# One kernel of attention and FFN layers: the last attention steps and the last FFN as one program, and a new order of the first part's calls

## The chip, the core and the metric

The kernel runs on one core of a Trainium2 chip. Its engines are TensorE (PE; its weight loads are PEld), VectorE (DVE), ScalarE (ACT), GpSimd (POOL) and SyncE (SP, which here issues DMAs). Each works through its own list of instructions in order, and they wait for each other on semaphores. The metric is device time in microseconds (us) of one execution.

## The reference, cut to what matters

```python
# x (8,256,256), ctx (8,64,256); everything float32
x = x + xattn0(layernorm(x), ctx, mask)          # one head: softmax(x ctx^T / 16) ctx
x = x + ffn0(layernorm(x), mxfp4(up), up_b, mxfp4(down), down_b)   # 256 -> 1024 -> 256, gelu
x = x + xattn1(layernorm(x), ctx, wq, wk, wv, wo, wk_ctx, wv_ctx, q_norm_w, k_norm_w)
        # 16 query heads, 4 key/value heads of 128, rms_norm and rope on q and k,
        # keys = 64 of the context and 256 of x (causal), then @ wo
x = x + ffn1(layernorm(x), int5(w_fc), int5(w_proj))   # h = relu(x @ w_fc.T); (h * h) @ w_proj.T

def int5(w):     # per block of 64 inputs, QMAX = 15
    base = max(abs(w)) / QMAX
    for s in linspace(0.4, 1.0, 16):          # the search
        scale = base * s
        err = sum((clip(round(w / scale), -QMAX, QMAX) * scale - w) ** 2)
        # the scale with the least err is kept (the first of equals)
    return clip(round(w / best), -QMAX, QMAX) * best
```

## The kernel before

Float32 products are made of three bf16 or fp16 products: each operand is held as a high part and a rest (`_hi`, `_lo`). The high part is made by ACT from PSUM, the rest by DVE, and PE runs hi*hi, hi*lo and lo*hi.

The program has three blocks one after the other, with a barrier of all engines between them.

`block_ab` is the first attention, the first FFN and the preparation of the second attention's weights and context keys. Its work is cut into some 40 kinds of small calls (`turn(n, b)`: transpose the normed rows of batch b for layer n; `score`, `mask`, `exps`, `probs`, `turn_probs`, `readout`: the attention of batch a; `up`, `gelu`, `gelu_high`, `gelu_low`, `down`: the FFN by batch and quarter; `fp4_*`: the mxfp4 rounding of a weight chunk; `piece_high`, `piece_rest`, `piece_low`: splitting one piece of a weight; `ctx_*`, `kt_*`: the context's keys and values). For each engine the order of these calls is written out as a list.

The search for int5 scales (`Search`) has 16 trials of 8 units of 128x512 weights. A unit is four instructions, in turn on ACT (`round`, line 98), DVE (`distance`, line 105), ACT (`square`, line 112) and DVE (`total`, line 118). Trials 0 to 7 are spread over `block_ab`, 8 to 15 over `block_c` as `find_*` 0 to 63.

`block_c` is the second attention: 64 steps p, 8 batches x 8 pairs of heads, in one loop over s with a software pipeline: in round s PE runs `project_kv(s+7)`, `turn_q(s+6)`, `score(s+4, 0)`, `finish(s-1)`, `values(s+1)`, `project_q(s+8)`, `score(s+4, 1)`, and the other engines what belongs to them, and one unit of the search (`find_*(s)`, s from 0 to 63). POOL makes the bias of each head (`biases`), without which ACT's `exps` can't start. The probabilities' hi and lo parts (`parts`, made by ACT's `highs` and DVE's `rests`) are transposed by DMAs that SP issues (`move`), and then used by `values`. Three PSUM banks `p_s` hold the scores of three heads in turn. When all projections are done (the round s = 60), SP loads the raw float32 weights `w_fc` and `w_proj` in two DMAs of 1 MB, in its queue between two transposes. After the loop DVE picks the scale of each block (`find.choose`, lines 128 to 132).

`block_d` is the second FFN, over 4 groups of 4 tiles of 128 rows. Beforehand and during group 0 the weights are made, in 8 chunks (order `MADE`): DVE scales, rounds (two instructions) and rescales (lines 2451 to 2455), POOL subtracts and adds (2430, 2432), PE transposes (2317), ACT and DVE split into hi and lo (2380, 2462). A group is, for each of 8 k: `up` (6 matmuls of 512 columns, line 2328), `Relu` on ACT (2399), the square (ACT in group 0, DVE later), hi on ACT (2409), rest on DVE (2496) and `down` (12 matmuls of 256 columns, line 2341), which stands two k behind `up`.

Of the kernel before, what the change touches and what calls it, by code (L numbers as in the profile page):

```python
# [17 lines left out]
P = 128  # L18
F32 = mybir.dt.float32
# [12 lines left out]
F = 1024  # L32
# [102 lines left out]
def block_ab(nc, dr, sb):  # L135

    with ExitStack() as ctx:
# [52 lines left out]
        def quarter(i):  # L190
# [35 lines left out]
        piece_hi, piece_out, piece_lo, minus_set, turn_out, ctxT_out = (sem(x) for x in (  # L226
            "piece_hi", "piece_out", "piece_lo", "minus_set", "turn_out", "ctxT_out"))
# [13 lines left out]
        up_out, gelu_done, gelu_out, gelu_hi, down_out, ffn_added, bias_added = (sem(x) for x in (  # L241
            "up_out", "gelu_done", "gelu_out", "gelu_hi", "down_out", "ffn_added", "bias_added"))
# [101 lines left out]
        def _(pe):  # L344
# [73 lines left out]
            def gelu_rest(b, j):  # L418
                pe.wait_ge(gelu_hi, 4 * b + j + 1)
                pe.wait_ge(minus_set, 1)  # L420
                nc.tensor.matmul(p_h[j % 2][:], minus[:], gT_hi[:, 2 * j:2 * j + 2, :], start=False, stop=True,
                                 skip_group_check=True).then_inc(gelu_out, 1)

# [68 lines left out]
            def turn_rest(b):  # L492
                pe.wait_ge(turn_hi[0], b + 1)
                pe.wait_ge(minus_set, 1)
                nc.tensor.matmul(p_t[b % 2][:], minus[:], aT_hi[:, b % 2], start=False, stop=True,
                                 skip_group_check=True).then_inc(turn_out, 1)

            def ctx_rest_t(h):
                pe.wait_ge(ctxT_hi_done, h + 1)
                pe.wait_ge(minus_set, 1)  # L500
                nc.tensor.matmul(p_t[h][:].rearrange("p h s -> p (h s)"), minus[:], sb["ctxT_hi"][:, h], start=False,
                                 stop=True, skip_group_check=True).then_inc(ctxT_out, 1)

# [12 lines left out]
            score(0)  # L516
            turn(0, 2)
# [4 lines left out]
            fp4_unturn(0, 0)  # L522
            turn(0, 3)
            fp4_unturn(0, 1)
            fp4_turn(1, 0)
            score(1)
            turn(0, 4)
            fp4_turn(1, 1)
            score(2)
            turn(0, 5)  # L530
            score(3)
# [3 lines left out]
            turn_probs(0)  # L535
            piece_rest(7)
            fp4_unturn(1, 0)
            readout(0)
            fp4_unturn(1, 1)
            fp4_turn(2, 0)  # L540
            score(4)
            turn(0, 6)
            fp4_turn(2, 1)
            turn_probs(1)
# [2092 lines left out]
```

## Time and profile before

| | us |
|---|---|
| median of 3 runs | 900.82 (899.53 to 904.87) |
| the profiled execution: time | 903.7 |
| the profiled execution: span | 901.5 |
| first instruction of the last FFN on DVE | 770.43 |
| end of PE's last matmul | 896.85 |

| engine | busy us | share |
|---|---|---|
| PE | 730.7 | 81% |
| DVE | 790.3 | 88% |
| ACT | 716.2 | 79% |
| POOL | 433.2 | 48% |

The three blocks lie at 0 to 256.5 us (`block_ab`), 256.5 to 770.4 (`block_c`) and 770.4 to the end (`block_d`). Busy shares over the whole span say little here, because each block has stretches with another limit: read them by stage. Where two instructions follow each other without a gap, the time from one's start to the next's start is what it costs its engine, and is a little less than the duration shown.

### The profile page before, as it was taken

The numbers are of one execution on the slowest core, as the hardware profiler recorded it, in microseconds if no ns is written. First come the engines' busy times: TensorE is split into PE (matmuls) and PEld (weight loads), VectorE is DVE, ScalarE is ACT, GpSimd is POOL, SyncE is SP. The second block draws the span as 40 slices with busy tenths as digits, with TensorE's granted clock in tenths as the row PEclk, the third lists the DMA queues.
The fourth block names the chain that finished last, engine by engine and source line by source line (L and its number), as shares of the span: only waits on it lengthen the run. The fifth ranks groups of instructions, "written<-read, shape, count | busy, mean of one in ns | idle before, by whom it ended". The sixth has DMA issues, their size and how long they took to land. (4 is left out here: it accounts for less than half of the span.)

```text
span 901.5 us, 19517 instructions
## 1 busy us (share of the span) xinstructions
PE 730.7 (81%) x5980; PEld 522.0 (58%) x5980; DVE 790.3 (88%) x1826; ACT 716.2 (79%) x2233; POOL 433.2 (48%) x855
## 2 busy tenths in 40 slices
PE   2774796589537899999999999999999866357997
PEld 2432574445314677777777777777777645235665
DVE  4799889888976899999999999999999958977664
ACT  2562799999936999999999999999999966234442
POOL 5632550264417666666666666666666610452000
PEclk9595896999758999999999999999999979579999
DMA  9412000011040554544544545444444572000001
GB/s 253 153 47 94 1 1 1 1 41 55 0 93 19 81 86 80 81 84 82 84 88 81 90 81 81 81 81 80 83 81 83 87 160 55 0 1 14 12 24 48
DMA packets 171206, 59.67 MB, mean 66 GB/s; under 512 B 155488, under 2 KB 169056, under 8 KB 170848
## 3 DMA queue, kind: packets, MB, share of 16 engines
q1 hardware_dynamic: 168176, 55.68, 31.4%
q10 hardware_dynamic: 2928, 2.75, 1.1%
q8 instruction: 49, 0.80, 0.4%
q14 instruction: 53, 0.43, 0.2%
HBM read 16.46 MB, written 2.10 MB: 21 GB/s over the span
## 5 line engine op out<-in xcount | busy, mean ns | idle before, releaser
L1947 ACT ACTIVATE c_p_s<-c_p_s,c_nbias,c_qrms 128x192 f32<-128x192 f32 (+1 forms) x256 | 213.4, 1121 | 0.5 <-POOL c_nbias L2065 0.5
L1947 ACT ACTIVATION_READ_ACCUMULATOR c_p_s<-c_p_s,c_nbias,c_qrms 128x1 f32 x256 | 171.0, 786 | 0.0
L1960 ACT ACTIVATE c_parts<-c_p_s,c_rinv 128x192 bf16<-128x192 f32 (+1 forms) x256 | 164.7, 1051 | 6.5 <-DMA c_pT<-c_parts 6.4
L112 ACT ACTIVATE off<-off,back 128x512 f32<-128x512 f32 x128 | 131.1, 1046 | 1.7 <-DVE off L105 1.6
L98 ACT ACTIVATE near<-mag,fifteen 128x512 uint8<-128x512 f32 x128 | 130.6, 1043 | 0.0
L1919 ACT ACTIVATE c_junk<-c_p_q 128x128 bf16<-128x128 f32 x256 | 105.1, 870 | 21.0 <-PE c_p_q L1801 21.0
L2140 DVE SCALAR_TENSOR_TENSOR c_parts<-c_p_s,c_rinv,c_parts 128x192 bf16<-128x192 f32 (+1 forms) x256 | 110.7, 474 | 6.8 <-ACT c_parts L1960 6.8
L2122 DVE TENSOR_REDUCE c_smax<-c_p_s 128x1 f32<-128x192 f32 (+1 forms) x256 | 95.1, 411 | 8.2 <-PE c_p_s L1850 8.2
L1850 PE MATMUL c_p_s<-c_kT,c_qT_hi 128*128 128x128 bf16 (+1 forms) x512 | 101.0, 248 | 0.0
L2065 POOL TENSOR_TENSOR c_nbias<-c_smax,c_qrms 128x2 f32<-128x2 f32 x128 | 25.2, 197 | 157.7 <-DVE c_smax L2122 157.7
L1919 ACT ACTIVATION_READ_ACCUMULATOR c_junk<-c_p_q 128x1 f32 x256 | 99.1, 798 | 0.0
L105 DVE SCALAR_TENSOR_TENSOR off<-mag,near 128x512 f32<-128x512 f32 x128 | 87.2, 691 | 2.8 <-ACT near L98 2.7
L118 DVE TENSOR_REDUCE err<-off 128x8 f32<-128x512 f32 x128 | 84.5, 670 | 3.6 <-ACT off L112 3.5
L2000 POOL TENSOR_TENSOR c_rot<-c_rc,c_rs 128x512 f32<-128x512 f32 x64 | 81.2, 1269 | 3.8 <-DVE c_rs L2089 3.8
L1970 ACT CAST vf_hi<-c_p_o 128x512 bf16<-128x512 f32 x64 | 74.9, 1170 | 5.5 <-PE c_p_o L1879 5.5
L2017 POOL TENSOR_TENSOR c_rms<-c_mean,neghalf 128x5 f32<-128x5 f32 x64 | 75.7, 1183 | 0.1
L1938 ACT CAST c_qT_hi<-c_p_xq 128x512 bf16<-128x512 f32 x64 | 74.5, 1164 | 1.0 <-PE c_p_xq L1830 1.0
L1897 PE MATMUL c_p_y<-wo_hi,vf_hi 128*128 128x256 bf16 x256 | 69.8, 273 | 0.1
L1897 PE MATMUL c_p_y<-wo_hi,vf_lo 128*128 128x256 bf16 x256 | 69.8, 273 | 0.0
L1897 PE MATMUL c_p_y<-wo_lo,vf_hi 128*128 128x256 bf16 x256 | 69.8, 273 | 0.0
L1848 PE MATMUL c_p_s<-kcT_hi,c_qT_hi 128*128 128x64 bf16 x256 | 49.6, 194 | 18.9 <-DVE c_parts L2140 11.6
L1850 PE MATMUL c_p_s<-c_kT,c_qT_lo 128*128 128x128 bf16 (+1 forms) x256 | 63.6, 248 | 0.0
(257 smaller groups left out, 2814.1 us busy)
## 6 DMA issues: line engine op xcount, KB each, us to landing
X<-in_x ACTq DMA_DIRECT2D x4, 512.0 KB, 11.5
a_stage_f<-in_wq SPq DMA_DIRECT2D x1, 2048.0 KB, 7.5
a_stage_f<-in_wo SPq DMA_DIRECT2D x1, 2048.0 KB, 8.4
c_pT<-c_parts SPq DMA_TRANSPOSE x128, 3.3
out<-X SPq DMA_DIRECT2D x8, 256.0 KB, 2.5
a_stage_f<-in_up SPq DMA_DIRECT2D x2, 512.0 KB, 8.9
a_stage_f<-in_down SPq DMA_DIRECT2D x2, 512.0 KB, 12.7
mag<-in_w_fc SPq DMA_DIRECT2D x1, 1024.0 KB, 15.1
```

The source lines that it names most:

```text
L98: self.nc.scalar.activation(self.near(n), self.mag(u), ACT.Relu, bias=self.sb["fifteen"][:, 0:1], scale=-float(INVERSES[self.first + b])). ...
L105: self.nc.vector.scalar_tensor_tensor(self.off(n), self.mag(u), -float(INVERSES[self.first + b]), self.near(n), ALU.mult, ALU.subtract).th ...
L112: self.nc.scalar.activation(self.off(n), self.off(n), ACT.Square, bias=self.sb["back"][:, x:x + 1], scale=float(SHRINKS[x])).then_inc(self ...
L118: self.nc.vector.tensor_reduce(self.sb["err"][:, self.first + b, u * self.CB:(u + 1) * self.CB], self.off(n).rearrange("p (a b) -> p a b", ...
L1850: last = nc.tensor.matmul(own, q[x], k[y], start=False, stop=m == 2, skip_group_check=True)
L1897: last = nc.tensor.matmul(p_y[:, t, :], o[x], w[y], start=j == 0 and i == 0 and t == 0 and n == 0, stop=h == NH - 1 and n == 2, skip_group ...
L1919: last = nc.scalar.activation(junk[:, r], p_q[:, r, :], ACT.Square, accum_out=ssq[:, t, r:r + 1])
L1947: last = nc.scalar.activation(s, s, ACT.Exp, bias=nbias[:, n % 4, t:t + 1], scale=qrms[:, 2 * j + i, t:t + 1], accum_out=rsum[:, n % 4, t: ...
L1960: last = nc.scalar.activation(parts[:, j % 2, i, at], p_s[n % 3][:, at], ACT.Copy, scale=rinv[:, n % 4, t:t + 1])
L2000: nc.gpsimd.tensor_tensor(rot[:, t, 0:REP], rc[:, 0:REP], rs[:, 0:REP], ALU.add).then_inc(q_rotated, 1)
L2122: last = nc.vector.tensor_reduce(smax[:, n % 4, t:t + 1], p_s[n % 3][:, OFF[t]:OFF[t] + ROW[t]], AX, ALU.max, negate=True)
L2140: last = nc.vector.scalar_tensor_tensor(parts[:, j % 2, i, ALL + OFF[t]:ALL + OFF[t] + ROW[t]], p_s[n % 3][:, at], rinv[:, n % 4, t:t + 1] ...
```

## The change

1. **One program for the end.** `block_c` and `block_d` become `block_cd`. The loop of rounds goes on as before up to s = 49 (`CUT = 50`). From there on the rest of the attention, the end of the search, the choice of scales, the making of the weights and the whole last FFN stand in one list of calls for each engine. There is no barrier between them. The tiles of the last FFN are laid over tiles that the attention has done with (its weights over `wq_hi` and `wq_lo`, `xn` over `wkv_hi`, `rect` and `sq` over `qT_hi`, the PSUM of the weight transposes over `p_q` and `p_xq`, of `up` over `p_s`, of `down` over `p_o` and `p_y`), with waits for the last use.
2. **The search begins eight rounds earlier** in that loop (`EARLY = 8`: `find_*(s + 8)`), so its unit 0 stands in round -8, and 58 to 63 in the list.
3. **Other engines and depths.** The two roundings of a weight chunk go from DVE to POOL (`deq_round`), and so does `normed`; `up` has three PSUM banks instead of two, and `gT_hi`, `gT_lo` four slots instead of two.
4. **The raw weights come in eight DMAs** of 256 KB, one between two transposes each, over the rounds 60 to 63, instead of two of 1 MB.
5. **The first part's order.** The lists of `block_ab` hold the same calls in another order on PE, ACT, DVE and POOL; three helpers that nothing called go.

```diff
-        FIRST, LAST = -8, STEPS + 3
+        FIRST, CUT = -8, 50
+        EARLY, LOADED = 8, STEPS - 4
...
-            for s in range(FIRST, LAST):
+            for s in range(FIRST, CUT):
                 highs(s + 3, 0)
                 turn_q(s + 6)
                 highs(s + 3, 1)
-                find_round(s)
+                find_round(s + EARLY)
...
+            def deq_round(q):
+                pool.wait_ge(deq_in, q + 1)
+                part(pool, deq_done, q - 1)
+                nc.gpsimd.tensor_scalar(tick[:, q % 2], unit[:, q % 2], MAGIC, MAGIC - QMAX, ALU.add, ALU.max
+                                        ).then_inc(deq_near, 1)
...
+            def w_change(q):
+                pool.wait_ge(deq_done, q + 1)
+                nc.gpsimd.tensor_tensor(change[:, q % 2], deq[:, q % 2], w_raw(q), ALU.subtract).then_inc(wq_done, 1)
...
+            def up(i, k):
+                n = FK * i + k
...
+                if n < 3:
+                    pe.wait_ge(rest_done, 2 * STEPS - 2 + n)
+                part(pe, rect_done, n - 2)
...
+            score(61, 1)
+            score(62, 0)
+            z_turn(0, 1)
+            finish(59)
+            w_turn(0)
+            score(62, 1)
+            values(60)
+            w_turn(1)
+            score(63, 0)
+            finish(60)
+            score(63, 1)
+            values(61)
+            up(0, 0)
+            w_turn(2)
+            finish(61)
+            up(0, 1)
+            values(62)
+            up(0, 2)
+            up(0, 3)
+            values(63)
+            w_turn(3)
+            finish(62)
+            finish(63)
+            w_turn(4)
+            down(0, 0)
...
-                if s + 3 == STEPS - 1:
-                    weights()
+                if 0 <= s - LOADED < NCH // 2:
+                    load(2 * (s - LOADED))
                 move(s - 1, 1)
+                if 0 <= s - LOADED < NCH // 2:
+                    load(2 * (s - LOADED) + 1)
```

POOL at the end of the attention and the start of the last FFN, before (`c_nbias` is the bias of a head, `d_moved` and `d_wq` the two steps of a weight chunk):

```order
790 L2065 TENSOR_TENSOR c_nbias<-c_smax,c_qrms 128x2 x6
791 L1712 UNCONDITIONAL_BRANCH
792 L2415 UNCONDITIONAL_BRANCH
793 L2422 TENSOR_SCALAR d_var<-d_mv 128x4
794 L2423 TENSOR_TENSOR d_rstd<-d_var,neghalf 128x4
795 L2430 TENSOR_TENSOR d_moved<-d_deq,xT_hi 128x512
796 L2432 TENSOR_TENSOR d_wq<-xT_hi,d_moved 128x512
```

and now (the roundings write `mag<-mag`, `w_change` is `off<-mag` and `err<-`):

```order
789 L2511 TENSOR_TENSOR c_nbias<-c_smax,c_qrms 128x2 x3
790 L2533 TENSOR_SCALAR mag<-mag 128x512
791 L2536 TENSOR_SCALAR mag<-mag 128x512
792 L2533 TENSOR_SCALAR mag<-mag 128x512
793 L2536 TENSOR_SCALAR mag<-mag 128x512
794 L2541 TENSOR_TENSOR off<-mag,xT_hi 128x512
795 L2544 TENSOR_TENSOR err<-xT_hi,off 128x512
796 L2511 TENSOR_TENSOR c_nbias<-c_smax,c_qrms 128x2
797 L2541 TENSOR_TENSOR off<-mag,xT_hi 128x512
798 L2544 TENSOR_TENSOR err<-xT_hi,off 128x512
799 L2511 TENSOR_TENSOR c_nbias<-c_smax,c_qrms 128x2 x2
```

The work on the first two chunks now stands between the biases of the last heads, instead of behind all of them and a barrier.

DVE at the choice of scales, before (`best`, `off` are the choice; `X` is the last addition of the attention; `d_stats` the first instruction of the last FFN):

```order
1438 L2152 TENSOR_TENSOR X<-c_p_y,X 128x512
1439 L118 TENSOR_REDUCE err<-off 128x8
1440 L128 TENSOR_REDUCE best<-err 128x64
1441 L129 TENSOR_TENSOR off<-err,best 128x1024
1442 L130 TENSOR_SCALAR off<-off 128x1024
1443 L131 TENSOR_TENSOR off<-off,shrinks 128x1024
1444 L132 TENSOR_REDUCE best<-off 128x64
1445 L1712 UNCONDITIONAL_BRANCH
1446 L2436 UNCONDITIONAL_BRANCH
1447 L2467 BN_STATS d_stats<-X 128x6 x4
```

and now (`c_rc`, `c_rs` are the rope of the last query projection, p = 63):

```order
1413 L2681 TENSOR_TENSOR c_rc<-c_p_q,cosw 128x512
1414 L2686 TENSOR_TENSOR c_rs<-c_p_q,sinw 128x512
1415 L3029 TENSOR_REDUCE best<-off 128x64
1416 L3035 TENSOR_TENSOR near<-base,best 128x64
1417 L3036 RECIPROCAL near<-near 128x64
1418 L2710 TENSOR_TENSOR c_qT_lo<-c_p_xq,c_qT_hi 128x4x128
1419 L2719 TENSOR_REDUCE c_smax<-c_p_s 128x1 x6
1420 L3049 TENSOR_TENSOR mag<-xT_hi,near 128x512
1421 L2755 TENSOR_TENSOR vf_lo<-c_p_o,vf_hi 128x512
```

The choice and the first weight chunk (line 3049) now stand ahead of the attention's last heads.

PE in the first part, after the same first 16 transposes, before (`a_p_s` is a score of the first attention, `a_p_h<-ctx_hi` a `piece_rest` of the context):

```order
4 L364 MATMUL a_p_t<-ident,wo_hi 128x128 x8
5 L378 MATMUL a_p_s<-ctxT_hi,wo_hi 128x64
6 L378 MATMUL a_p_s<-ctxT_lo,wo_hi 128x64
7 L378 MATMUL a_p_s<-ctxT_hi,wo_hi 128x64 x2
8 L378 MATMUL a_p_s<-ctxT_lo,wo_hi 128x64
```

and now:

```order
4 L364 MATMUL a_p_t<-ident,wo_hi 128x128 x8
5 L462 MATMUL a_p_h<-xT_lo,ident 64x512
6 L463 MATMUL a_p_h<-ctx_hi,a_minus 64x512
7 L462 MATMUL a_p_h<-xT_lo,ident 64x512
8 L463 MATMUL a_p_h<-ctx_hi,a_minus 64x512
```

The splitting of the context now stands ahead of the first scores; shifts of this size run through all the lists of the part.

## Rows read from the trace of the kernel before

**Rows 1.** Stretches of the span: length, busy us (instructions) by engine, clock, DMA share

```profile
core 0: us, PE busy (x) PEld busy (x) DVE busy (x) ACT busy (x) POOL busy (x), PEclk, DMA share, GB/s
0.00:256.50 256.50, 168.18 (x988) 108.28 (x988) 216.26 (x433) 193.33 (x416) 107.01 (x191) 0.81 0.18 57
256.50:304.00 47.50, 32.77 (x219) 20.30 (x220) 33.39 (x75) 26.71 (x121) 29.04 (x58) 0.81 0.40 70
304.00:669.80 365.80, 353.76 (x3408) 268.71 (x3407) 363.89 (x955) 365.09 (x1353) 232.45 (x501) 1.00 0.49 83
729.80:742.00 12.20, 4.81 (x29) 3.12 (x29) 3.18 (x8) 3.85 (x11) 0.20 (x1) 0.60 0.86 193
770.40:819.70 49.30, 26.67 (x139) 16.76 (x140) 43.10 (x76) 18.37 (x32) 26.07 (x20) 0.73 0.00 1
819.70:897.60 77.90, 71.60 (x502) 48.86 (x502) 46.63 (x86) 33.36 (x56) 3.11 (x4) 1.00 0.06 21
```

**Rows 2.** PE in one round of the attention (start us, us, line, operands)

```profile
669.84 0.27 PE L1801 MATMUL c_p_kv<-wkv_hi,xT_hi 128*128 128x256 bf16 x1
...
670.49 0.60 PE L1830 MATMUL c_p_xq<-ident,c_rot 128*128 128x128 f32 x4
670.93 0.19 PE L1848 MATMUL c_p_s<-kcT_hi,c_qT_hi 128*128 128x64 bf16 x1
...
671.71 0.27 PE L1897 MATMUL c_p_y<-wo_hi,vf_hi 128*128 128x256 bf16 x1
...
673.02 0.38 PE L1871 MATMUL c_p_o<-c_pT,c_v_hi 128*128 128x512 bf16 x1
...
674.65 0.38 PE L1801 MATMUL c_p_q<-wq_hi,xT_hi 128*128 128x512 bf16 x1
...
676.25 0.19 PE L1848 MATMUL c_p_s<-kcT_hi,c_qT_hi 128*128 128x64 bf16 x1
```

**Rows 3.** The chain of work that ended last, in the last FFN (start us, us, what)

```profile
819.69 1.47 PE d_p_y L2341 x12
821.16 1.29 PE d_p_h L2328 x6
...
838.88 0.87 PE d_p_t L2351 x8
...
895.35 1.50 PE d_p_y L2341 x12
```

**Rows 4.** DVE in a round of the attention

```profile
702.14 0.27 DVE L2084 TENSOR_TENSOR c_rc<-c_p_kv,cosw 128x128 f32<-128x128 f32 x1
...
702.72 0.74 DVE L2122 TENSOR_REDUCE c_smax<-c_p_s 128x1 f32<-128x192 f32 x2
...
704.14 0.88 DVE L2140 SCALAR_TENSOR_TENSOR c_parts<-c_p_s,c_rinv,c_parts 128x192 bf16<-128x192 f32 x2
704.93 0.68 DVE L2113 TENSOR_TENSOR c_qT_lo<-c_p_xq,c_qT_hi 128x512 bf16<-128x512 f32 x1
705.53 0.87 DVE L2140 SCALAR_TENSOR_TENSOR c_parts<-c_p_s,c_rinv,c_parts 128x192 bf16<-128x192 f32 x2
...
707.58 0.68 DVE L2158 TENSOR_TENSOR vf_lo<-c_p_o,vf_hi 128x512 bf16<-128x512 f32 x1
```

**Rows 5.** DVE from the attention's last addition into the last FFN

```profile
762.88 1.86 DVE L128 TENSOR_REDUCE best<-err 128x64 f32<-128x1024 f32 x1
...
770.43 1.41 DVE L2467 BATCH_NORM_STATS2 d_stats<-X 128x6 f32<-128x256 f32 x4 [0.54 <-PEq L1712]
```

**Rows 6.** POOL's groups of instructions (count; busy us, mean ns; idle before)

```profile
L2430 POOL TENSOR_TENSOR d_moved<-d_deq,xT_lo 128x512 f32<-128x512 f32 x4 | 6.2, 1561 | 8.4 <-DVE d_deq L2455 8.4
...
L1139 POOL TENSOR_SCALAR drop<-keep 128x512 f32<-128x512 f32 x1 | 0.6, 619 | 0.1
```

**Rows 7.** ACT and one wait in the attention's tail

```profile
737.27 0.84 ACT L1960 ACTIVATE c_parts<-c_p_s,c_rinv 128x192 bf16<-128x192 f32 x2 [6.40 <-DMA c_pT<-c_parts]
```

**Rows 8.** Longest of 13 waits of DVE, 0 to 256.5 us (total us, times, longest)

```profile
DVE valid L1322 <- POOL keep L1137: 6.4, 1, 6.4
```

More of the change, by code:

```diff
@@ L1909, in _ @@
                 score(s + 4, 1)
+            project_kv(57)
+            turn_q(56)
+            finish(49)
+            project_q(58)
+            score(54, 0)
+            project_kv(58)
+            turn_q(57)
+            values(51)
+            score(54, 1)
+            project_q(59)
+            score(55, 0)
+            values(52)
+            turn_q(58)
+            project_kv(59)
+            score(55, 1)
+            score(56, 0)
+            finish(50)
+            project_q(60)
+            score(56, 1)
@@ new lines, in _ @@
+            values(53)
+            turn_q(59)
+            score(57, 0)
+            finish(51)
+            finish(52)
+            score(57, 1)
+            project_kv(60)
+            values(54)
+            finish(53)
+            score(58, 0)
+            score(58, 1)
+            project_q(61)
+            turn_q(60)
+            project_kv(61)
+            values(55)
+            finish(54)
+            project_kv(62)
+            finish(55)
+            values(56)
+            project_q(62)
@@ new lines, in _ @@
+            score(59, 0)
+            project_kv(63)
+            score(59, 1)
+            project_q(63)
+            values(57)
+            turn_q(61)
+            finish(56)
+            turn_q(62)
+            score(60, 0)
+            values(58)
+            score(60, 1)
+            score(61, 0)
+            turn_q(63)
+            z_turn(0, 0)
+            finish(57)
+            values(59)
+            finish(58)
+            score(61, 1)
+            score(62, 0)
+            z_turn(0, 1)
@@ L1911, in _ @@
+            down(3, 6)
+            down(3, 7)
         @block.scalar
@@ L1992, in _ @@
+            g_high(3, 5)
+            g_high(3, 6)
+            g_high(3, 7)
         @block.gpsimd
@@ new lines, in _ @@
+            rope_q(62)
+            rope_k(63)
+            choose_far()
+            maxima(59, 0)
+            inverses(58, 1)
+            values(56)
+            turn_q(60)
+            maxima(59, 1)
+            choose_shrink()
+            inverses(59, 0)
+            values(57)
+            rests(58, 1)
+            rests(59, 0)
+            inverses(59, 1)
+            add(55)
+            turn_q(61)
+            rests(59, 1)
+            rope_q(63)
+            choose_first()
+            choose_step()
@@ new lines, in _ @@
+            turn_q(62)
+            maxima(60, 0)
+            maxima(60, 1)
+            maxima(61, 0)
+            deq_unit(0)
+            values(58)
+            turn_q(63)
+            inverses(60, 0)
+            inverses(60, 1)
+            deq_unit(1)
+            deq_scale(0)
+            rests(60, 0)
+            rests(60, 1)
+            values(59)
+            z_low(0, 0)
+            maxima(61, 1)
+            inverses(61, 0)
+            deq_scale(1)
+            rests(61, 0)
+            z_low(0, 1)
```

2220 lines of the change are left out of this document (1458 added, 762 removed).

## The prediction

> **What bounds the kernel now.** I read the stretches first, then the engines inside one stretch, then the chain that ended last. In the stretches [rows 1] the limit changes five times. In the first part DVE is busy 216.3 of 256.5 us and ACT 193.3. From 256.5 to 304, where the second attention's pipeline fills, nobody is full: ACT 26.7 of 47.5. From 304 to 669.8 PE is busy for 96.7% of the time and DVE and ACT for over 99%, so a round costs what it costs and nothing there can move. Then come the stretches that matter: 729.8 to 742, where PE does 4.8 us of work in 12.2 behind the raw weights' DMAs, and 770.4 to 819.7, where PE is busy 26.7 of 49.3 us at a mean clock of 0.73, because the last FFN's group 0 waits for its weights. Between them DVE alone chooses the scales, from 762.9 to 770.4, with everybody else waiting [rows 5]. From 819.7 on PE is the limit: the chain alternates `up` and `down` without a gap [rows 3].
>
> **Part one: the end as one program.** I add up PE's work from a point that both programs share: 669.84, where `project_kv(57)` opens round 50 [rows 2]. The same rows give PE's cost of each call, start to start: `project_kv` 0.65, `turn_q` 0.44, `score` 0.78, `finish` 1.31, `values` 1.63; `project_q` 1.30 (the 1.60 to the next row, less a gap of 0.30). Left of the attention are 7, 8, 20, 15, 13 and 6 of them: 4.6 + 3.5 + 15.6 + 19.7 + 21.2 + 7.8 = 72.4 us. The last FFN has 32 `up` of 1.29 and 32 `down` of 1.31 (rows 3; the 1.47 and 1.50 there are those behind a wait), 4 transposes of rows at 0.87 and 8 of weight chunks at half of that: 90.1. Together 162.5 us. PE's last matmul ended at 895.35 + 1.50 = 896.85 [rows 3], so 227.0 us were spent on it: 64.5 are waits and low clock. That is all that can be won here.
>
> How much comes back is set by when the weights can start, and that is DVE's. Its costs [rows 4]: a pair of `rests` 0.79, of `maxima` 0.74, anything of 128x512 0.60, rope of k 0.58, and 0.08 for a reciprocal, my estimate as the part of a small instruction that is left between large ones. Before the first chunk's `deq_unit(0)` its new list holds 14 `rests`, 15 `maxima`, 7 ropes of q (1.2) and of k, 7 `turn_q`, 8 `values`, 14 reciprocals, 6 and 7 of the search, an addition and the statistics (1.8): 54.9 us, and the choice, 7.8 with its last two. It reached round 50 at 671.1 (707.58 in these rows is `values(55)`; less five rounds of 7.3), so chunk 0 is scaled at 671.1 + 54.9 + 7.8 + 0.6 = 734.4. The choice thus costs nothing by itself any more only if DVE isn't the limit there; it is, so I count it in full.
>
> POOL then rounds chunk 0 and 1 (four instructions) and changes chunk 0 (two). No row shows that rounding on POOL. The bounds are 0.62, a 128x512 of one input, and 1.56, one of two inputs [rows 6]; I take 1.0, nearer to the first, which has the same operands. With 1.5 for each instruction of `w_change`: 734.4 + 4.0 + 3.0 = 741.4. PE stands at `w_turn(0)` after 59.1 us of work (all of the above but 3 scores, 4 `values`, 4 `finish`, plus 2 half transposes), at 728.9. So the new wait is **12.5 us**, and behind it in PE's list are `score(62, 1)` and the whole rest. From there 103.4 us of work are left: 844.8.
>
> Added to that: the waits inside the last three groups, which stay. From 819.69 to 896.85 there were 28 `down`, 25 `up` and 3 transposes, 71.6 us of work in 77.2, so 5.6. Then three short waits in the mixed stretch, about 6 us together, worked out from the list: `values(63)` behind its DMA 2.5, the first `down` behind the attention's last addition 0.6, the transposes of group 1 behind POOL's `normed(1)` 3. And a lower clock after the 12.5 us: in 770.4 to 819.7 it was 0.73 of 2.4 GHz, that is about half of the time at 1.2, and PE had been idle before. I take 4 us (bounds 0 and 10). End of PE: 844.8 + 5.6 + 6 + 4 = 860.4, against 896.85: **-36.5 us**. Bounds: -46.5 without the last two terms, -26 with 10 us more of waits.
>
> The chunks 3 to 7 I cost at nothing: at 5 us of POOL each, and 4 for `normed(1)`, the last is ready at about 778. From 741.4 to then PE has 14 us of the attention left and 24 of the FFN (17 calls and the transposes), together 38 for 37. If that cover is gone, see the first rival. The raw weights' eight DMAs I cost at nothing too (in before the two made ACT wait 6.4 us [rows 7]); the bound is the 7.4 us that PE lost there [rows 1].
>
> On moving elementwise work to POOL: a 128x512 of two inputs took 1.56 us there [rows 6] against 0.68 on DVE [rows 4], 2.3 times. The Trainium skill, GPSIMD Engine Reference, section Engine selection, speaks against this move: elementwise work belongs on VectorE, GpSimd is about twice as slow with two inputs, and about at line rate with one. By its last clause a rounding would take about the 0.68 of DVE, and the first `w_turn` would come 1.3 us earlier than in the sum; left on DVE, as the rule has it, the 16 roundings would lengthen DVE's list, which is what is late here.
>
> **Part two: the search eight rounds earlier.** Eight units less stand in the tail; that is in DVE's count above (6 and 7 instead of 14). They stand in the filling rounds instead: 8 times 1.2 us on ACT and on DVE, 9.6, where ACT has 20.8 us idle of 47.5 [rows 1]. Most of that idle time is at its beginning, and the last three filling rounds are nearly full, so I take +3 (bounds 0 and 9.6).
>
> **Part three: the first part's new order.** The same work. What it can win is DVE's waits, 36 us in 13 rows, of which the longest, 6.4, waits for the first data [rows 8] and a new order can't help; perhaps 25 are within reach, and a new order makes waits of its own. Without a reason to favour a place I take a quarter, **-6** (bounds -15 and +5).
>
> **Sum.** -36.5 + 3 - 6 = -39.5. The profiled execution took 903.7 with a span of 901.5, so I expect 864.2 for one like it; it lay 2.9 over the median of the runs, and on that median the forecast is 861.3.
>
> **Rivals.**
> *POOL is the bound of group 0.* If DVE and POOL hold each other up, each POOL instruction of a chunk takes about one DVE instruction more: 1.27 + 0.69 = 1.96, four a chunk, 7.8. In the trace `d_moved` has 1.56 as its mean where the shortest are about 1.27, which speaks for some of it. Eight chunks from 734.4 and 4 for `normed(1)` end at 801, the last is split at 803, PE then has 20 `up`, 28 `down` and 2 transposes left, 64.2 + 5.6, and the clock's 4: 877, so -20 instead of -36.5, and 878 in all. The Trainium skill, SBUF — State Buffer, section Who interferes with whom, describes this: the two share a port pair as an exclusive lock, when DVE reads two SBUF inputs and GpSimd reads SBUF.
> *The list fits better than I think.* No short waits and no low clock: -46.5; the first part at -15 and the filling for nothing: 839.
> *Little is left.* The lists fit so badly on the chip that heads and chunks take turns in waiting, about 900. For it speaks only that POOL's chunk work stands ahead of the biases of the last heads; but 12 such instructions of 1 to 1.5 are 15 us, and these are in the sum.
> *Slower: the eight raw loads.* SP's queue is in order, each load stands ahead of a transpose, and each transpose ahead of a `values`. If each of the eight stops PE as the pair did, 7.4 us [rows 1], that is 59, and 861 becomes 920. It decides from 39.5 / 8 = 4.9 us a load. Against it: each moves a quarter of the bytes of one of the pair, and PE has `up` calls to run meanwhile.
>
> **How the numbers follow.** Forecast 0.60, POOL 0.18, better fit 0.14, little left 0.04, slower 0.04. The point is 861. The range goes down to the better fit with some room, 836, and up to the POOL case with the first part's gain gone and a little of the filling, 886. About 1% is what a measurement of this kernel can tell from no change: faster 0.92, same 0.04, slower 0.04.
>
> **What would show it.** In the changed profile the first weight transposes of PE should stand near 740 less the shift of the earlier parts, with 10 to 15 us of PE's idle time before them, and the attention's last addition near 763. From about 780 PE should be busy nine tenths and more. If POOL is the bound, PE waits on the weight chunks until 800. The first part should end between 241 and 262 us. I am wrong above all if the choice of scales comes much later than 731, if transposes behind the loads take over 5 us, or if the first part's order does more than shuffle waits.

## The result

The changed kernel took **890.93 us** (median of four runs, 890.86 to 891.01), the kernel before 900.17 beside it. The ratio is 0.9886 with a 95% interval of 0.9852 to 0.9921, so it is faster by 9.2 us. The prediction was 861, with a range of 836 to 886: the direction is right, the gain is a quarter of the forecast, and the time lies 4.9 us above the range.

The profiled execution spans 889.1 us against 901.5. I divide it at the same two calls as the prediction did: the first `project_kv` of the second part (259.5 before, 258.4 after), and `project_kv(57)`, which opens round 50 (669.8 and 671.4). PE's last matmul ended at 896.8 and ends at 884.5. (The marks are the second matmul of each of these calls, 0.1 to 0.2 us behind its first. The profiled execution of before lay 3.5 us over the median of its runs, so the spans show 12.4 us where the medians show 9.2, and single stretches can be off by as much.)

| stretch | before | after | difference | predicted |
|---|---|---|---|---|
| first part | 259.5 | 258.4 | -1.1 | -6 |
| filling and rounds | 410.4 | 413.1 | +2.7 | +3 |
| from round 50 to PE's end | 226.9 | 213.0 | -13.9 | -36.5 |

So 22.6 of the 27 us that are missing are missing in the tail. The stretches of the changed kernel (columns as in [rows 1]):

```profile
core 0: us, PE busy (x) PEld busy (x) DVE busy (x) ACT busy (x) POOL busy (x), PEclk, DMA share, GB/s
0.00:257.00 257.00, 168.21 (x979) 111.00 (x989) 217.37 (x433) 193.01 (x417) 102.12 (x191) 0.85 0.18 57
257.00:306.00 49.00, 27.91 (x218) 18.20 (x223) 42.25 (x87) 35.05 (x135) 30.11 (x58) 0.90 0.39 68
306.00:671.40 365.40, 350.71 (x3356) 268.50 (x3405) 365.40 (x959) 365.40 (x1356) 231.06 (x501) 1.00 0.48 83
671.40:737.50 66.10, 56.15 (x511) 42.08 (x512) 62.39 (x154) 52.74 (x193) 44.74 (x83) 0.95 0.44 86
737.50:776.00 38.50, 30.80 (x252) 21.89 (x250) 27.59 (x59) 26.42 (x68) 32.69 (x26) 0.96 0.51 97
776.00:826.00 50.00, 34.87 (x200) 22.03 (x198) 25.27 (x52) 15.77 (x28) 40.47 (x29) 0.83 0.00 1
826.00:889.00 63.00, 57.08 (x410) 40.01 (x408) 36.04 (x55) 25.28 (x44) 5.20 (x4) 0.99 0.10 34
```

The filling now holds more DVE and ACT work, as meant: DVE is busy for 42.3 of 49 us (33.4 of 47.5 before) and ACT for 35.1 (26.7). The hole of [rows 1] at 770.4 is smaller but has not gone: from 776 to 826 PE is busy for 34.9 of 50 us, and the busiest engine there is POOL, 40.5 us. What fills it shows in POOL's groups between 730 and 812 (count; busy us, mean ns; idle before), which answer to [rows 6]:

```profile
L2533 POOL TENSOR_SCALAR mag<-mag 128x512 f32<-128x512 f32 x8 | 17.1, 2138 | 3.1 <-DVE mag L3049 2.6
L2536 POOL TENSOR_SCALAR mag<-mag 128x512 f32<-128x512 f32 x8 | 15.4, 1928 | 0.7
L2526 POOL TENSOR_SCALAR wkv_hi<-X,c_d_mv,c_d_rstd 128x256 f32<-128x256 f32 x8 | 10.3, 1298 | 0.1
L2544 POOL TENSOR_TENSOR err<-xT_hi,off 128x512 f32<-128x512 f32 x4 | 6.0, 1509 | 0.3
```

The first two lines are the two roundings of a chunk, 2.14 and 1.93 us on average. I had taken 1.0 for each, with 1.56 as the upper bound. The 16 of them are 32.5 us instead of 16. Who pays for that is in the waits of DVE in the same stretch (total us, times, longest):

```profile
DVE mag L3064 <- POOL mag L2536: 23.0, 8, 6.4
DVE wq_hi L3072 <- ACT wq_hi L2224: 1.6, 1, 1.6
```

DVE comes to its scaling (line 3064) eight times and waits each time, 23.0 us in all, and what stands behind it in its list waits too. The worst place is the attention's last `finish`. The chain that ended last, there (start us, us, what):

```profile
775.76 2.43 POOL mag L2533
...
778.27 1.94 POOL mag L2536
...
780.24 1.74 DVE mag L3064
781.98 0.60 DVE wq_lo L3072
782.58 0.61 DVE vf_lo L2755
...
783.24 2.76 PE c_p_y L1934 x12
```

PE waits 6.9 us here for DVE's `vf_lo`, the last step of `values(63)`:

```profile
783.24 0.40 PE L1934 MATMUL c_p_y<-wo_hi,vf_hi 128*128 128x256 bf16 x1 [6.86 <-DVE vf_lo L2755]
```

That step needed only ACT's cast, done at 775.3, but it stands behind the scaling of chunk 5 in DVE's list, which waits for POOL. The roundings, which feed the last FFN, thus hold up the attention.

PE's first weight transpose (the wait in brackets):

```profile
750.57 0.44 PE L1948 MATMUL c_p_q<-ident,err 128*128 128x128 f32 x2 [1.90 <-POOL err L2544]
```

### The profile page after: what moved, and what is told of

Its sections match the earlier page's. It is cut to its first block and busy times, and to the rows that moved or that the text cites. A ratio compares the mean times of both kernels' runs of the same rounds, so it can differ in the third digit from the quotient of the medians.

```text
span 889.1 us, 19480 instructions
## 1 busy us (share of the span) xinstructions
PE 725.7 (82%) x5913; PEld 523.7 (59%) x5980; DVE 776.3 (87%) x1794; ACT 713.7 (80%) x2233; POOL 486.4 (55%) x887
## 5 line engine op out<-in xcount | busy, mean ns | idle before, releaser
L2188 ACT ACTIVATE c_p_s<-c_p_s,c_nbias,c_qrms 128x192 f32<-128x192 f32 (+1 forms) x256 | 202.9, 1042 | 7.1 <-POOL c_nbias L2511 7.1
L2201 ACT ACTIVATE c_parts<-c_p_s,c_rinv 128x192 bf16<-128x192 f32 (+1 forms) x256 | 157.8, 975 | 5.8 <-DVE c_rinv L2728 5.6
L2188 ACT ACTIVATION_READ_ACCUMULATOR c_p_s<-c_p_s,c_nbias,c_qrms 128x1 f32 x256 | 157.2, 709 | 0.0
L112 ACT ACTIVATE off<-off,back 128x512 f32<-128x512 f32 x128 | 126.8, 1004 | 6.4 <-DVE off L105 6.4
L98 ACT ACTIVATE near<-mag,fifteen 128x512 uint8<-128x512 f32 x128 | 126.1, 998 | 0.3 <-PEq L137 0.3
L2160 ACT ACTIVATE c_junk<-c_p_q 128x128 bf16<-128x128 f32 x256 | 99.9, 791 | 10.2 <-PE c_p_q L1838 10.2
L2511 POOL TENSOR_TENSOR c_nbias<-c_smax,c_qrms 128x2 f32<-128x2 f32 x128 | 27.2, 212 | 129.9 <-DVE c_smax L2719 129.5
L2160 ACT ACTIVATION_READ_ACCUMULATOR c_junk<-c_p_q 128x1 f32 x256 | 93.9, 721 | 0.0
L2211 ACT CAST vf_hi<-c_p_o 128x512 bf16<-128x512 f32 x64 | 69.8, 1091 | 3.8 <-PE c_p_o L1916 3.8
L2179 ACT CAST c_qT_hi<-c_p_xq 128x512 bf16<-128x512 f32 x64 | 69.6, 1088 | 2.9 <-PE c_p_xq L1867 2.9
## 6 DMA issues: line engine op xcount, KB each, us to landing
X<-in_x ACTq DMA_DIRECT2D x4, 512.0 KB, 11.5
```

Source lines behind the costliest of these rows:

```text
L98: self.nc.scalar.activation(self.near(n), self.mag(u), ACT.Relu, bias=self.sb["fifteen"][:, 0:1], scale=-float(INVERSES[self.first + b])). ...
L112: self.nc.scalar.activation(self.off(n), self.off(n), ACT.Square, bias=self.sb["back"][:, x:x + 1], scale=float(SHRINKS[x])).then_inc(self ...
L2160: last = nc.scalar.activation(junk[:, r], p_q[:, r, :], ACT.Square, accum_out=ssq[:, t, r:r + 1])
L2188: last = nc.scalar.activation(s, s, ACT.Exp, bias=nbias[:, n % 4, t:t + 1], scale=qrms[:, 2 * j + i, t:t + 1], accum_out=rsum[:, n % 4, t: ...
L2201: last = nc.scalar.activation(parts[:, j % 2, i, at], p_s[n % 3][:, at], ACT.Copy, scale=rinv[:, n % 4, t:t + 1])
```

## The experiments

Each time is a median in us, and the ratio with its interval is to the kernel before, run on the same chip. "Tail" is the time from `project_kv(57)` to PE's end in the profiled execution; before it is 226.9. The kernels were run in five groups, and the kernel before had medians of 899.9 to 901.7 us in them, so kernels of different groups are better compared by their ratios: there a difference of a us or two between medians says little.

| kernel | us | ratio | tail |
|---|---|---|---|
| changed kernel | 890.9 | 0.9886 [0.9852, 0.9921] | 213.0 |
| round_dve | 878.0 | 0.9763 [0.9747, 0.9779] | 197.9 |
| round_no_clamp | 872.9 | 0.9690 [0.9659, 0.9721] | 195.8 |
| normed_fast | 886.1 | 0.9834 [0.9810, 0.9857] | 206.1 |
| no_clamp_normed | 865.4 | 0.9611 [0.9583, 0.9639] | 186.1 |
| round_split_normed | 868.8 | 0.9646 [0.9629, 0.9663] | 189.7 |
| split_stat_moved | 867.3 | 0.9628 [0.9605, 0.9651] | 188.8 |
| split_both_moved | 868.5 | 0.9649 [0.9625, 0.9674] | 190.3 |
| choice_short | 866.7 | 0.9608 [0.9581, 0.9635] | 187.7 |
| search_early_only | 901.1 | 1.0015 [1.0002, 1.0028] | 224.5 |
| old_first_order | 890.6 | 0.9894 [0.9875, 0.9912] | 212.7 |
| best_old_order | 865.7 | 0.9591 [0.9566, 0.9617] | 188.6 |

**Why a rounding takes 2 us on POOL: pool_forms.**

```diff
+            for _ in range(3):
+                for form in (add_max, min_add, add_mult, mult_mult, mult_add, add_add, sub_mult, sub_mult_cols,
+                             add_mult_cols):
+                    form()
```

> The changed kernel with 27 more instructions at the end of POOL's list, where POOL had nothing left to do: nine forms of a TENSOR_SCALAR, three times each, on tiles that are dead by then (output unchanged). In the changed kernel the two roundings of a chunk took 2.14 and 1.93 us on POOL, where I had assumed 1.0 each. Theory A: the price is in the pair of operations. Then (add, mult) and (mult, mult) of 128x512 take 0.62 to 1.2 us, and the pairs with a maximum or minimum, and the subtraction of normed, take 1.9 (128x512) and 1.2 (128x256). Theory B: the price is contention with DVE or the place of the tiles in that stretch. Then all forms of 128x512 take nearly the same here, either all about 1.9 or all about 0.6 to 1.2. The time of the whole is of no interest; about 50 us of POOL's work from 831 on should end near or a little after the last store, 889 to 900.

Its one execution took 892.8 us. POOL's groups at the end of that kernel (mean ns is the number to read). Lines 2680, 2683, 2686, 2689, 2692, 2695 and 2698 are (add, max), (min, add), (add, mult), (mult, mult), (mult, add), (add, add) and (subtract, mult); 2701 and 2705 are (subtract, mult) and (add, mult) with columns as scalars.

```profile
L2698 POOL TENSOR_SCALAR mag<-mag 128x512 f32<-128x512 f32 x3 | 7.2, 2412 | 0.2
L2695 POOL TENSOR_SCALAR mag<-mag 128x512 f32<-128x512 f32 x3 | 6.4, 2135 | 0.2
L2680 POOL TENSOR_SCALAR mag<-mag 128x512 f32<-128x512 f32 x3 | 6.4, 2117 | 0.3
L2683 POOL TENSOR_SCALAR mag<-mag 128x512 f32<-128x512 f32 x3 | 6.3, 2114 | 0.3
L2701 POOL TENSOR_SCALAR mag<-mag,c_d_mv,c_d_rstd 128x256 f32<-128x256 f32 x3 | 4.5, 1514 | 0.3
L2686 POOL TENSOR_SCALAR mag<-mag 128x512 f32<-128x512 f32 x3 | 2.6, 879 | 0.2
L2692 POOL TENSOR_SCALAR mag<-mag 128x512 f32<-128x512 f32 x3 | 2.5, 835 | 0.2
L2689 POOL TENSOR_SCALAR mag<-mag 128x512 f32<-128x512 f32 x3 | 2.5, 829 | 0.2
L2705 POOL TENSOR_SCALAR mag<-mag,c_d_mv,c_d_rstd 128x256 f32<-128x256 f32 x3 | 2.1, 702 | 0.3
```

This is theory A. With the same tiles, shape and neighbours, it is 0.83 to 0.88 us for the pairs that hold a multiplication with an add or another multiplication, 2.11 to 2.41 for the others at 128x512. (add, add) is long too, so it isn't the maximum that costs; and (subtract, mult) is long where (add, mult) is short. Single ones:

```profile
846.52 1.93 POOL L2680 TENSOR_SCALAR mag<-mag 128x512 f32<-128x512 f32 x1
848.53 1.93 POOL L2683 TENSOR_SCALAR mag<-mag 128x512 f32<-128x512 f32 x1
850.55 1.00 POOL L2686 TENSOR_SCALAR mag<-mag 128x512 f32<-128x512 f32 x1
...
852.64 0.62 POOL L2692 TENSOR_SCALAR mag<-mag 128x512 f32<-128x512 f32 x1
```

The shortest are 1.93 and 0.62; what comes on top in some rows, 0.3 to 0.6 us, comes on top of both kinds, while DVE works beside them. It makes 0.2 to 0.3 us of the means. That this part is contention with DVE is likely and wasn't tested apart, since DVE is at work beside nearly all of these rows. In any case it is the small part, and the pair of operations the large one. The row that I took as the nearest, 0.62 for `drop<-keep` [rows 6], is an (add, mult).

**What the price did to the time: round_no_clamp, round_dve, normed_fast, no_clamp_normed.** The first:

```diff
-                nc.gpsimd.tensor_scalar(tick[:, q % 2], unit[:, q % 2], MAGIC, MAGIC - QMAX, ALU.add, ALU.max
+                nc.gpsimd.tensor_scalar(tick[:, q % 2], unit[:, q % 2], MAGIC, 1.0, ALU.add, ALU.mult
...
-                nc.gpsimd.tensor_scalar(whole[:, q % 2], tick[:, q % 2], MAGIC + QMAX, -MAGIC, ALU.min, ALU.add
+                nc.gpsimd.tensor_scalar(whole[:, q % 2], tick[:, q % 2], -MAGIC, 1.0, ALU.add, ALU.mult
```

> The changed kernel, its roundings still on POOL and in the same places of the list, but written with the pairs (add, mult) that took 0.62 to 1.0 us at 128x512 instead of 1.93 to 2.2; the maximum and the minimum, which clamp the rounded weight to 15 steps, are left out. So this is the kernel that the prediction had in mind, with POOL instructions of at most 1.0 us. Theory A: the size of this one term is the whole error of the tail. Then the time from the 57th project_kv to PE's end falls from 213.0 to about 190.5 us and the kernel takes 867 to 870 us. Theory B: other terms were wrong as well (short waits behind DVE's list, the lower clock after each wait, PE's own work): the tail stays at 196 to 201 and the kernel takes 874 to 880 us, like the one with the roundings on DVE (878.0). Theory C: POOL's length doesn't matter: 888 to 891 us.

```profile
L2533 POOL TENSOR_SCALAR mag<-mag 128x512 f32<-128x512 f32 x8 | 6.2, 772 | 3.5 <-DVE mag L3049 3.4
L2536 POOL TENSOR_SCALAR mag<-mag 128x512 f32<-128x512 f32 x8 | 5.3, 657 | 0.7
```

The roundings took 0.77 and 0.66 us, and the kernel 872.9: 18.0 less than the changed kernel, three fifths of the 29.6 that were missing. That is between the theories: 3 us above A and 1 below B, with a tail of 195.8, B's lower end. So this term is most of the error and not all of it. The next takes the roundings off POOL altogether:

```diff
             deq_unit(1)
+            deq_round(0)
             deq_scale(0)
```

> The changed kernel with the 16 roundings back on DVE, each pair just ahead of its chunk's scaling. In the changed kernel POOL's 16 roundings take 32.5 us between 739 and 808, and DVE stands 23 us before its scalings waiting for them; on DVE they took 0.66 and 0.43 us in the kernel before, 8.7 us in all. Theory A: POOL's roundings are what is late, by their own length. Then the last chunk is split 20 us or more earlier than 813, the largest wait of PE (6.9 us before the attention's last finish, behind DVE) goes, and the kernel takes 873 to 880 us. Theory B: DVE's list is the limit there as the prediction had it, and POOL's extra length lies beside it. Then 8.7 us more of DVE make it 891 to 897. Theory C: PE's own work and the low clock set the end: 886 to 892.

It took 878.0, in the range of theory A: 12.9 us less, though DVE, which the prediction took for the limit, has 7.8 more to do. PE's wait of 6.9 us has gone, but the last chunk was split 14 us earlier than in the changed kernel (800.2 against 814.1) and not the 20 that theory A asked for. DVE's waits between 730 and 812 in that kernel:

```profile
DVE c_rot L3094 <- ACT wkv_lo L2229: 11.5, 4, 4.7
DVE wq_hi L3064 <- ACT wq_hi L2224: 1.4, 1, 1.4
```

Those for POOL's roundings have gone; what is left waits for the transposed rows of the next group, which POOL's `normed` makes. The edit of that one, in `normed_fast`:

```diff
+                nc.gpsimd.tensor_scalar(nmean[:], mv[:, :, 0], -1.0, 1.0, ALU.mult, ALU.mult)
...
-                    last = nc.gpsimd.tensor_scalar(xn[:, t, :], X[:, GT * i + t, :], mv[:, t, 0:1], rstd[:, t:t + 1],
-                                                   ALU.subtract, ALU.mult)
+                    last = nc.gpsimd.tensor_scalar(xn[:, t, :], X[:, GT * i + t, :], nmean[:, t:t + 1], rstd[:, t:t + 1],
+                                                   ALU.add, ALU.mult)
```

> The changed kernel with one edit: POOL's normed adds a negated mean instead of subtracting the mean. In the trial forms (subtract, mult) with columns as scalars took 1.22 us and more at 128x256, (add, mult) 0.56; in the changed kernel the four instructions of a normed took 4.9 to 6.3 us and PE waited 1.7, 1.9 and 1.4 us for those of groups 1 to 3. One small POOL instruction per group is added (0.2 us). Theory A: POOL is what is late, then these waits go and the chunks 6 and 7, which stand behind normed(1), come 2.8 us earlier: 883 to 886 us. Theory B: the waits of PE move to the next step, 889 to 891 us.

It took 886.1, at the edge of theory A: a `subtract` turned into an `add` is worth 4.9 us by the medians. The intervals of the two ratios just overlap, but all four runs (882.4 to 886.7) are below all four of the changed kernel (890.9 to 891.0). Both edits together:

> The changed kernel with both of POOL's slow pairs of operations replaced: the roundings as (add, mult) without their clamp, the normed with an added negated mean. Alone the first gave 18.0 us (872.9) and the second 4.9 (886.1). Theory A: they are separate terms, of chunks 0 to 7 and of the rows of groups 1 to 3: 867 to 869 us, and the time from the 57th project_kv to PE's end is 190 to 193 us, the prediction's 190.5. Theory B: with the roundings short, POOL isn't late any more and normed's length is hidden: 871 to 873 us.

It took 865.4, a little below theory A. The two are separate terms, 18.0 and 4.9 alone and 25.5 together. This is nearly the kernel that the prediction had in mind, though it leaves out the clamp and its roundings, 0.78 and 0.66 us, are shorter than the 1.0 assumed. Its tail is 186.1 where the sum had 190.5:

```profile
core 0: us, PE busy (x) PEld busy (x) DVE busy (x) ACT busy (x) POOL busy (x), PEclk, DMA share, GB/s
674.00:860.10 186.10, 168.59 (x1363) 122.04 (x1364) 148.85 (x315) 119.72 (x331) 93.71 (x142) 0.99 0.29 59
```

**A version that keeps the clamp: round_split_normed, split_stat_moved, split_both_moved.**

```diff
+            def deq_round(q):
+                act.wait_ge(deq_in, q + 1)
+                part(act, deq_near, 2 * q)
+                nc.scalar.activation(near8(q), unit[:, q % 2], ACT.Relu, bias=sb["fifteen"][:, 0:1], scale=-1.0
+                                     ).then_inc(deq_near, 1)
...
+                nc.gpsimd.tensor_scalar(whole[:, q % 2], near8(q), -1.0, QMAX, ALU.mult, ALU.add).then_inc(deq_near, 1)
...
-                nc.vector.tensor_tensor(blocks(deq[:, q % 2]), blocks(whole[:, q % 2]), wide(step, q), ALU.mult
+                nc.vector.scalar_tensor_tensor(blocks(deq[:, q % 2]), blocks(whole[:, q % 2]), -QMAX, wide(step, q), ALU.max, ALU.mult
```

> The changed kernel with normed as above (add of a negated mean) and the rounding shared out: ACT rounds one chunk into uint8 (Relu of 15 minus the weight in steps, as the search does it, 0.6 us), POOL turns it back with (mult, add), 0.62 to 0.95 us, and the lower clamp goes into DVE's scaling as its first operation, so DVE gets nothing more to do. ACT gets 8 instructions of 0.6 us, POOL loses 16 of 2.0 and gets 8 of about 0.8. Theory A: what is late is the sum of POOL's and DVE's work on the chunks; this takes 26 us off POOL and adds none to DVE, so it beats the roundings on DVE (878.0) by 4 to 9 us: 869 to 874 us. Theory B: one more hand-over per chunk (ACT's list in order, DVE to ACT to POOL to DVE) costs what the shorter work gives: 876 to 880 us. Theory C: as in B, but ACT's attention work behind a waiting round is late: over 885 us.

It took 868.8, just below theory A's 869 to 874. One instruction on ACT (0.73 us on average) and one on POOL (0.66) do what two on POOL did in 4.07, and the hand-over that was added costs less than that gives. Then one call was moved:

```diff
-            stat(0)
             rope_q(57)
...
             rope_k(57)
+            stat(0)
```

> The kernel with the rounding shared between ACT, POOL and DVE (868.8 us) with one call moved: the statistics of group 0 (1.8 us of DVE) stand behind rope_k(57) instead of ahead of rope_q(57), where the lists begin. In all traces DVE waits 2.6 us and ACT 3.1 just behind this place, PE 2.2 ahead of project_q(58). Theory A: the statistics delay the ropes, POOL's rotation and biases behind them, ACT's exponentials, and so come back as DVE's own wait; moved into that wait they cost nothing: 866 to 867.5 us. Theory B: the wait comes from the lists' change of pattern at that place and stays: 868 to 870.

It took 867.3 (five runs, 866.3 to 867.8, against 867.6 to 869.7), inside theory A. DVE's wait just behind this place, in the kernel without and with the move:

```profile
681.90 0.69 DVE L2726 TENSOR_TENSOR c_qT_lo<-c_p_xq,c_qT_hi 128x512 bf16<-128x512 f32 x1 [2.60 <-ACT c_qT_hi L2184]
```

```profile
677.92 0.69 DVE L2726 TENSOR_TENSOR c_qT_lo<-c_p_xq,c_qT_hi 128x512 bf16<-128x512 f32 x1 [0.88 <-ACT c_qT_hi L2184]
```

The wait fell by 1.7 and the median by 1.5 us. The ranges overlap a little and so do the intervals of the ratios, so by the times alone it is likely and not shown; the trace supports it: the first weight transpose came 74.9 us into round 50's stretch instead of 76.5. The other call that was moved:

```diff
             values(56)
+            add(55)
...
-            add(55)
```

> As the one before it (the statistics moved), and the addition 55 on DVE stands behind values(56) instead of six calls later: it waits for PE's finish(55), which ended at 717, while DVE came to it at 731 and PE waited 3.3 us for it. Theory A: PE's idle time there was on the path: 2 to 3 us less than with the statistics moved alone, 863 to 866. Theory B: DVE's list sets the time up to the first weight chunk, so PE's wait moves to its next step: within 1 us of the one with the statistics moved alone.

It took 868.5, which rules out theory A (863 to 866); it is 1.2 us above the kernel without this move, where theory B had allowed 1. PE's 3.3 us wait for the addition is replaced by another on the same engine, 0.7 us later when counted from round 50; the two rows are of the kernels without and with the move:

```profile
727.89 0.37 PE L1939 MATMUL c_p_y<-wo_hi,vf_hi 128*128 128x256 bf16 x1 [3.29 <-DVE X L2765]
```

```profile
730.52 0.63 PE L1872 MATMUL c_p_xq<-ident,c_rot 128*128 128x128 f32 x4 [2.70 <-DVE c_qT_lo L2726]
```

**Is DVE's list alone the limit ahead of the first chunk? choice_short.**

```diff
-                nc.vector.tensor_tensor(cand, sb["err"][:], sb["best"][:].unsqueeze(1).to_broadcast(trials), ALU.is_equal
+                nc.vector.tensor_tensor(cand[:, 0:1], sb["err"][:, 0:1], sb["best"][:].unsqueeze(1), ALU.is_equal
```

The other three are cut to one candidate in the same way. The kernel leaves out 15 of 16 candidates, so it is a trial and not a version to use.

> The kernel with shared rounding and the statistics moved (867.3 us), in which four of the choice's instructions on DVE work on the first of the 16 candidates alone; the other 15 are left out of the choice of scales. That shortens them from 1.1, 0.5, 1.1 and 1.8 us (start to start) to 0.1 to 0.2 each, about 4 us less of DVE between 717 and 732. Theory A: DVE's list alone sets when the first weight chunk is scaled, and the rest hangs on that: the first transposes of weights come about 4 us earlier than 746.1 and the kernel takes 862.5 to 865 us. Theory B: PE's own work or the hand-overs set it: within 1 us of 867.3.

It took 866.7 against 867.3: theory B. Counted from round 50, the first weight transpose came at 73.9 instead of 74.8 us (stretches of this kernel; the one with the full choice has 74.90):

```profile
670.90:744.80 73.90, 62.92 (x594) 48.34 (x596) 67.67 (x173) 60.65 (x213) 45.35 (x90) 0.98 0.44 85
```

DVE's busy time up to there fell by 3.2 us and 0.9 of it arrived; the rest became waits of DVE for ACT and PE (for `exps`, 1.2 us more, for a `score`, 0.9, for a cast of `values`, 0.2). In both kernels POOL had the first chunk ready 2.1 us before PE came to transpose it, and PE came without a wait. So DVE alone wasn't the limit there once POOL was mended, and neither was the first chunk: the lists of the attention hold each other.

**The search eight rounds earlier: search_early_only.**

```diff
-                find_round(s)
+                find_round(s + 8)
```

> The kernel before with one edit: the search runs eight rounds earlier. From the first to the 57th project_kv the kernel before took 410.4 us and the changed one 413.0, so the filling costs 2.6. Theory A: the last rounds are bound by PE's work as well (7.1 of 7.24 us a round), so that the eight searches that fall out of them give little back, up to 0.15 us a round: 901 to 903 us. Theory B: each search unit taken from the end gives back its 1.2 us of DVE: 893 to 895 us.

It took 901.1 against 899.9, theory A: 0.15% slower, with an interval that begins just above 1. In the profiled executions the filling took 1.3 us more (411.7 for 410.4 us) and the tail 2.4 less (224.5 for 226.9), but the one of before was a long run, so these two don't decide; by the medians, of 10 and 13 runs, this part by itself gains nothing and loses 1.2 us. What it does within the changed kernel wasn't tried apart.

**The first part's order: old_first_order, best_old_order.** The lists of `block_ab` are those of the kernel before, in the changed kernel and in split_stat_moved.

> The changed kernel with the first part (to 257 us) in the order of the kernel before; the joined end and the earlier search stay. In the traces the second part's first project_kv started at 258.4 us, against 259.5 before. Theory A: the new order is worth 1.1 us and no more: 892 us. Theory B: it is worth the 6 us of the prediction, and the second part's filling gave 5 of them back: 896 to 897, with the time from the first to the 57th project_kv about 5 us shorter than the 413.1 of the changed kernel.

> The kernel with shared rounding and the statistics moved (867.3 us), with the first part in the order of the kernel before. In the changed kernel going back to that order made 0.3 us (890.6 for 890.9). Theory A: the new order is worth nothing that lasts: 866 to 868.5 us, though the second part's first project_kv comes about 1 us later. Theory B: it was worth some us that the late chunks hid there: 870 to 873.

They took 890.6 and 865.7, against 890.9 and 867.3: going back costs nothing either time. Whether it gains anything isn't shown, as the intervals of the ratios overlap both times. The 1.1 us at the start of the second part aren't shown either. In the traces of the ten kernels with the new order its first `project_kv` came at 257.6 to 260.2 us and `project_kv(57)` at 669.7 to 673.9, although they are alike up to there; with the old order and the early search it was 259.1 and 259.6, and 670.0 and 672.3. DVE waits 40.2 us up to 256.5 before and 39.3 after, so the new order only moves the waits. The longest in the changed kernel:

```profile
DVE wo_lo L1336 <- PE a_p_s L378: 7.7, 4, 3.7
DVE valid L1292 <- POOL keep L1107: 6.5, 1, 6.5
```

The one for the first data [rows 8] stayed at its length (6.5 for 6.4), and the others add up nearly as before.

## Why the prediction was wrong, step by step

**The price of a rounding on POOL failed.** The step was "I take 1.0, nearer to the first, which has the same operands", with the bounds 0.62 and 1.56. Measured: 2.14 and 1.93, above the upper bound. The bound was the longest row with two inputs, on the assumption that inputs and size make the price; in pool_forms the pair of operations does, by a factor of three. With short pairs the same kernel takes 18.0 us less. The second instance of the step is `normed(1)`, "4 us", for which no row was named. It took 5.4, and those of the groups 2 and 3 took 6.1 and 6.3; with the short pair they took 2.6, 3.6 and 3.6, and the kernel 4.9 us less.

**So the chunks 3 to 7 at nothing failed with it.** "At 5 us of POOL each [...] the last is ready at about 778": it was changed at 810.9, for a chunk took 6.8 us and DVE's scalings stood between. The first rival, POOL as the bound of group 0, is what happened (PE's last weight transposes at 811, where it had 801, and 803 for the split). It ran from the scaling of chunk 0 to the last change in 66.4 us, where the trace has 71.9, from a start at 734.4, where the trace has 739.0, and so reached 878. Its reason was contention, 1.96 us an instruction through DVE. It had the place right, and the price of a rounding by luck (1.96, measured 2.14 and 1.93), the cause wrong, and a chance of 0.18. What looks like contention is 0.3 to 0.6 us in the rows where it shows, and 0.2 on the mean of the first rounding. The Trainium skill, SBUF — State Buffer, section Who interferes with whom, lets the loser stand still for the whole of the other's instruction. The trace agrees in single rows: the `deq_scale` at 780.24 took 1.74 us beside POOL where its shortest took 0.69. That rule doesn't explain the 1.93. The Trainium skill, GPSIMD Engine Reference, section Engine selection, has one-input work on GpSimd roughly at line rate. Here that holds nearly for (add, mult), 0.62 us against 0.43 for a rounding on DVE in the kernel before, and not for (add, max), 1.93. Its advice to leave elementwise work on VectorE was right for the long pairs, as round_dve is 12.9 us faster than the changed kernel; with the short pairs POOL was the better place, 872.9 against 878.0, though without the clamp.

**The first transpose at 741.4, 12.5 us of waiting before it.** It came at 750.6; round 50 had begun 1.5 later, so 7.7 of lateness are its own. 3.1 are DVE's (the scaling input was ready at 739.0 instead of 735.9, behind the 2.6 us wait at `turn_q(56)`), 4.4 the four roundings, 8.4 instead of 4.0. PE waited 14.3 us up to then, near the 12.5 foreseen in size, but in seventeen places, the longest of them 3.3 for DVE's addition and only 1.9 at the transpose itself. So the size was in part luck: the prediction had one wait for the weights, and most of it was waits inside the attention, which stay (11.8 us) in no_clamp_normed, where PE doesn't wait for the first chunk at all.

**The sum for the tail, 190.5, measured 213.0.** PE's waits were 34.2 us instead of 24.1, which is 10.1 more. Its busy time was 178.9, where work and low clock had been 166.5. The count of the work was right: the matmuls of this tail at the median spacing of their kind are 161.9 us, an estimate from the trace, for 162.5. But prices from start to start leave out the end of the last matmul before each wait (0.27 us long where the next one starts after 0.11); with some 30 waits that is another 5.5, a term the sum didn't have. Spacings longer than the median make 11.5 us, most of it the low clock, not 4: the granted clock fell with PE's waits, to 0.50 from 779 to 785 and 0.83 from 776 to 826. 10.1 + 5.5 + 7.5 - 0.6 = 22.5, the whole difference. Waits and clock are for the most part results of the first step: in no_clamp_normed the waits are 17.5, the long spacings 2.5 and the clock 0.99.

**The search at +3** is in keeping with the traces (+2.7 in the changed kernel, +1.3 alone), but kernels with the same code up to round 50 spread from 412.1 to 415.7 there, so they can't confirm it closely. **The eight loads at nothing** were right: from 745 to 776, where six of the eight were issued, PE stood 0.7 us in all ahead of a matmul with a transposed tile (`c_pT`), 0.3 of it for the DMA, so the rival of 7.4 a load has no support. **The first part at -6** was wrong: the kernel with the new order is 0.3 us slower than the one with the old in the first pair of runs, which is no difference. I had written that "a new order makes waits of its own" and yet counted a quarter of DVE's waits as a gain, without naming one wait that would go. The new order has as many.

Put together: 861.3 as forecast; 25.5 more for the two prices on POOL and 6.3 more for the first part make 893.1, and 890.9 was measured. The 2 us between them fit roundings that were shorter in the trial than the 1.0 assumed; no run shows that part. The mechanism of the change (weights made beside the last heads) is as predicted, and gives 35.8 us where its POOL instructions are short.

## What to carry to other kernels

Before work is moved to another engine, look for a row with the same operations on that engine, and not only the same shape; where there is none, measure the form at the end of a list where it costs nothing. In lists that are drawn up ahead, a price that is wrong by 1 us comes back on other engines: here as 23 us of DVE's waits, behind which the attention's last values stood. And when the lists hold each other, removing one visible wait of PE (3.3 us) gave nothing, and 3.2 us less of one engine's work gave 0.9; look first which engine is busiest in the stretch. A single trace couldn't tell a us or two here: kernels that are alike up to round 50 reached it up to 4 us apart.

## What the runs showed of the hardware

- On POOL a TENSOR_SCALAR of 128x512 f32 took 0.62 us at its shortest as (add, mult) or (mult, add), and 1.93 as (add, max), (min, add) or (add, add). As (subtract, mult) it was the longest, 2.41 on average and never under 2.31. With columns as scalars at 128x256, (add, mult) took 0.56 and (subtract, mult) 1.22 at their shortest. On DVE, in the kernel before, both roundings took 0.43 at their shortest; the mean of the first was 0.66 because two of its eight took 1.37, beside a POOL instruction. A uint8 input was no dearer on POOL: (mult, add) from uint8 took 0.62 at its shortest, 0.66 on average.
- The best complete version that was found, 865.7 us (ratio 0.9591), is the changed kernel with the rounding shared out, the added mean, the moved statistics and the first part's old order.
